# Last layer: FFN answers stored in slot order and gathered by token; the mixture's dispatch first on GpSimd

## The chip, the cores and the metric

One core of one Trainium2 chip runs the whole program. The metric is the device time of one launch in microseconds (us); three runs of the kernel before are given.

## The reference, cut to what matters

2048 tokens of 128 channels pass four layers; each does `x = x + s * silu(g)`, where `s` comes from an attention part and `g` from a feed-forward part, both of the normalised `x`. Only the last layer is touched. Its two parts each hold a mixture of experts with 8 experts and 2 experts for a token:

```
s part:  mix = sum over the 2 chosen of gate * (silu(t @ W1[e]) * (t @ W3[e])) @ W2[e]     # "the mixture"
g part:  h = t @ mlp1[e] + b1[e];  glu = min(h[even], 7);  lin = clip(h[odd], -7, 7)
         y = (glu * sigmoid(1.702 * glu) * (lin + 1)) @ mlp2[e] + b2[e]                    # "the FFN"
         g = t + sum over the 2 chosen of gate * y
```

## The kernel before, in words

Everything is float32. A mixture of experts is computed by slots: each token's row is written twice (once for each chosen expert) into a table in HBM (`xs3` for the FFN, `xs2` for the mixture) that is ordered by expert and padded to tiles of 128 slots. GpSimd does this with indirect DMAs of 128 rows, 32 scatters for each table ("the dispatch", class `Dispatch`, line L816). Behind its 128 channels a row in the table carries the number of its place in the answers' table, token + 2048 * choice (`n.rows_ids`, `n.t1_ids`); in `xs2` it carries its gate too.

Class `LastExperts` then walks through 78 tiles: 39 of the FFN (tile number t under 39), then 39 of the mixture (k = t - 39). The steps of a tile and their lines, which are those of the profile:

- SyncE loads the 128 rows of the tile (L3296), 8 tiles ahead;
- TensorE transposes them (`pe_turn`, L3317); ScalarE copies that out with the gain (L3377);
- TensorE multiplies by the first weights (`pe_first`, L3336); for the FFN, VectorE adds the bias and clips (`dve_sum`, L3427, L3429, L3430); ScalarE takes silu (L3391 for the FFN, L3394 for the mixture); VectorE multiplies (`dve_a`, L3441 or L3444);
- TensorE transposes the product (`pe_middle`, L3349), ScalarE copies it out (L3403), TensorE multiplies by the second weights (`pe_second`, L3359);
- VectorE writes the answer `y` into one of 28 buffers (`dve_y`, L3452 for the FFN, L3457 for the mixture);
- ScalarE makes whole numbers of the places that came with the rows (`back_to`, L3383), and GpSimd scatters the 128 answers to their places in `ys3` or `ys2` (L3493). Nothing but GpSimd issues indirect DMAs.

The order on each engine is written out by hand; in iteration t of the steady loop TensorE does middle(t-3), turn(t+3), second(t-4), first(t), and VectorE a(t-2), y(t-4), sum(t). All engines work strictly in order.

On GpSimd the two streams are interleaved: before the scatter of FFN tile t come two scatters of the mixture's dispatch (from t = 2 on), and after every odd tile GpSimd waits until what it has sent has landed:

```
take(send, 2)
...
if t % 2 and self.SEND <= t < self.SEND + NT:
    g.wait_ge(*self.sent.sent.at(2 * (t - self.SEND) + 1))
    g.wait_ge(*self.returned(t // 2))
```

The loads of the mixture's rows may start when all 32 dispatch scatters have landed. The loads of the FFN's answers by token (class `Back`, L839: 8 plain loads of 256 KB by SyncE) wait for the last FFN scatter; `FfnGate` on VectorE then forms `g` (L3638, L3641) and the parts of the end, interleaved with the mixture's tiles. After the last mixture scatter has landed, 8 loads bring the mixture's answers (L839), and `Ending` adds them and stores the output.

## Time and profile before

| | us |
|---|---|
| median of 3 runs | 922.22 (920.23 to 923.19) |
| the profiled execution, span from its first to its last instruction | 921.0 |
| span against the median of the runs | 1.2 less |
| TensorE busy over the span | 692.4 |
| VectorE busy | 595.3 |
| ScalarE busy | 399.3 |
| GpSimd busy | 292.5 |
| FFN's and mixture's tiles, first scatter to last | 718.0 to 904.6 |
| mean granted TensorE clock | 0.870 |

Times on the trace count from the span's start. A time that is no duration is such a place. The profile gives the execution's span; what the runs' own time holds beyond it is taken as the 1.2 us of the table. The granted clock is a share of 2.4 GHz, so 0.5 is 1.2 GHz. "Issue" as a releaser means that the profile shows nothing that the engine waited for; "remote" or "another core or an unknown queue" is a semaphore that rose by nothing on record just then.

### The profile page before, as it was taken

The page shows a single profiled execution, that of the slowest core. Times are in us where ns is not written, and L with a number is a line of the kernel's source. Part 1 is how long each engine was busy: PE and PEld are TensorE (multiplying, and loading weights), DVE is VectorE, ACT ScalarE, POOL GpSimd, SP SyncE. Part 2 cuts the span into 40 slices and gives each one's busy share as a digit, 9 for nine tenths or more (in the row PEclk, how much of TensorE's full clock was granted, in tenths as well). Part 3 has the DMA queues.
Part 4 walks back from the last instruction along what each step waited for, and adds up shares of the span by engine and source line. Part 5 has one row for each costly group of instructions (what it writes and reads, how often), then busy time and mean ns, then how long its engine had stood idle before and what let it go on. Part 6 is the DMA issues. An engine that isn't in the chain of part 4 may idle for free. (4 is left out here: it accounts for less than half of the span.)

```text
span 921.0 us, 14463 instructions
## 1 busy us (share of the span) xinstructions
PE 692.4 (75%) x4255; PEld 516.3 (56%) x4255; DVE 595.3 (65%) x1590; ACT 399.3 (43%) x990; POOL 292.5 (32%) x303
## 2 busy tenths in 40 slices
PE   4999866743979379328986988999976677749991
PEld 2999834632767248327875674656544444426560
DVE  4797487538688611286667567889947665636685
ACT  3201334534735123164444446767756333326660
POOL 1373143540000265300100002445410555665552
PEclk9999878865799779768997899999997699969996
DMA  9991001220100140319008431222100122112515
GB/s 286 244 281 77 1 27 44 68 69 0 47 0 1 11 47 9 93 51 391 1 1 156 124 86 34 75 78 73 53 25 17 48 61 60 57 54 57 163 58 141
DMA packets 79564, 72.97 MB, mean 79 GB/s; under 512 B 9618, under 2 KB 73885, under 8 KB 78977
## 3 DMA queue, kind: packets, MB, share of 16 engines
q1 hardware_dynamic: 68000, 57.56, 23.3%
q0 software_dynamic: 7072, 12.40, 5.2%
q10 hardware_dynamic: 4416, 2.10, 0.9%
q8 instruction: 37, 0.61, 0.3%
q14 instruction: 39, 0.31, 0.1%
HBM read 42.85 MB, written 27.46 MB: 76 GB/s over the span
## 5 line engine op out<-in xcount | busy, mean ns | idle before, releaser
L3493 POOL DMA_INDIRECT ys<-work,back_to x78 | 78.9, 1011 | 83.7 <-DVE work L3452 38.0
L3336 PE MATMUL banks<-weights,work 128*128 x156 | 91.6, 673 | 7.8 <-issue 6.2
L2535 DVE TENSOR_REDUCE work<-banks 128x2 f32<-128x512 f32 x128 | 83.5, 683 | 14.4 <-PE banks L2526 13.1
L3349 PEld LDWEIGHTS banks<-consts,work 128*128 128x128 f32 x156 | 21.8, 155 | 79.4 <-issue 52.5
L3359 PE MATMUL banks<-weights,work 128*128 x312 | 54.8, 303 | 5.4 <-DVE work L3452 3.2
L3349 PE MATMUL banks<-consts,work 128*128 128x128 f32 x156 | 34.3, 305 | 32.1 <-DVE work L3441 15.5
L816 POOL DMA_INDIRECT xs<-t,idx x48 | 49.1, 1023 | 28.7 <-DMA ys<-work,back_to 15.4
L2526 PE MATMUL banks<-work 96*128 96x256 bf16 x256 | 49.3, 277 | 9.1 <-DVE work L2535 6.0
L1196 POOL DMA_INDIRECT g<-rows,back_to x16 | 15.3, 958 | 120.4 <-DVE back_to L1922 115.8
L3359 PEld LDWEIGHTS banks<-weights,work 128*128 128x128 f32 x312 | 46.2, 213 | 8.1 <-issue 7.7
L2939 PE MATMUL banks<-work 99*128 99x256 bf16 x256 | 48.7, 275 | 1.7 <-issue 1.6
L3391 ACT ACTIVATE work<-work 128x256 f32<-128x256 f32 x39 | 16.2, 415 | 69.2 <-DVE work L3429 51.4
L3427 DVE TENSOR_TENSOR work<-banks,weights 128x512 f32<-128x512 f32 x39 | 27.0, 692 | 24.1 <-PE banks L3336 10.9
L816 POOL DMA_INDIRECT xs<-weights,idx x32 | 31.4, 982 | 28.2 <-PE banks L2939 25.7
L3033 ACT ACTIVATE tT<-banks 128x512 f32<-128x512 f32 x64 | 36.5, 598 | 7.5 <-PE banks L2939 5.2
L885 PE MATMUL banks<-consts,g 128*128 128x128 f32 x32 | 7.4, 427 | 41.3 <-DVE g L417 41.3
L2526 PEld LDWEIGHTS banks<-work 96*128 96x128 bf16 x256 | 20.8, 98 | 28.3 <-DVE work L2535 12.6
L3336 PEld LDWEIGHTS banks<-weights,work 128*128 128x128 f32 x156 | 25.8, 207 | 15.6 <-issue 14.8
L567 PE MATMUL banks<-consts,xn 128*128 128x128 f32 x48 | 11.7, 438 | 29.7 <-DVE xn L417 20.1
L3377 ACT ACTIVATE work<-banks,weights 128x128 f32<-128x128 f32 x74 | 30.6, 414 | 7.7 <-PE banks L3317 5.2
L3033 ACT ACTIVATE weights<-banks 128x512 f32<-128x512 f32 x48 | 28.5, 593 | 11.8 <-PE banks L2939 10.5
L1161 ACT ACTIVATE work<-banks,weights 128x320 f32<-128x320 f32 x32 | 16.3, 527 | 39.7 <-PE banks L1135 19.2
(508 smaller groups left out, 1946.1 us busy)
## 6 DMA issues: line engine op xcount, KB each, us to landing
weights<-in_w SPq DMA_DIRECT2D x1, 6668.0 KB, 19.6
weights<-in_w SPq DMA_DIRECT2D x1, 4569.5 KB, 33.8
work<-xs SPq DMA_DIRECT2D x62, 64.5 KB
weights<-in_r SPq DMA_DIRECT2D x1, 2950.5 KB, 26.5
xs<-zero SPq DMA_DIRECT2D x1, 2600.0 KB, 26.1
xs<-zero SPq DMA_DIRECT2D x1, 2580.0 KB, 33.5
work<-xs SPq DMA_DIRECT2D x39, 65.0 KB
weights<-in_w SPq DMA_DIRECT2D x1, 2124.5 KB, 12.1
```

The lines of the kernel that those rows point to most:

```text
L816: g.indirect_dma_start(self.table[:, :], bass.IndirectOffsetOnAxis(ap=idx[:, j, t:t + 1], axis=0), self.rows[:, t, :], None, **more).then_ ...
L1161: a.activation(self.hid[e % 2][:, f, :], n.bank(2 + f, cap), ACT.Gelu, bias=n.w1["b1"][:, 4 * e + f:4 * e + f + 1]).then_inc(*self.a.up())
L2526: ins = pe.matmul(ps[:, r * NS:(r + 1) * NS], q[0:self.ROWS, h * NS + r * 128:h * NS + r * 128 + 128], k[0:self.ROWS, h * NS:(h + 1) * NS] ...
L2535: v.tensor_reduce(self.mxb[:, 2 * h:2 * h + 2], self.n.bank(bank).rearrange("p (r n) -> p r n", r=2), AX, ALU.max, negate=True).then_inc(* ...
L2939: ins = pe.matmul(ps[:, kt * NS:(kt + 1) * NS], k[0:h.ROWS + 3, hd * NS + kt * 128:hd * NS + kt * 128 + 128], q[0:h.ROWS + 3, hd * NS:(hd ...
L3033: a.activation(h.PT[s % 8], bank(2 + s % 3), ACT.Exp, scale=float(np.float32(8.0) ** np.float32(-0.5))).then_inc(*h.exp.up())
L3336: pe.matmul(self.mid(t), self.hT[t % 4], w1[:, bass.ds(off * 4, 512)], start=True, stop=True).then_inc(*self.prod1.up())
L3349: ins = pe.transpose(self.mid(m)[:, 128 * f:128 * f + 128], self.ha[m % 4][:, 128 * f:128 * f + 128], self.c["ident"])
L3359: ins = pe.matmul(self.y_bank(m), self.at_[m % 4][:, 128 * f:128 * f + 128], w2[:, bass.ds(self.pe_off[m] * 2 + 128 * f, 128)], start=(f = ...
L3377: a.activation(self.hT[t % 4], self.turn_bank(t), ACT.Identity, scale=gain, bias=bias).then_inc(*self.xT.up())
L3427: v.tensor_tensor(hm, self.mid(t), n.r3["mlp1_b"][:, bass.ds(off * 4, 512)], ALU.add).then_inc(*self.sum.up())
L3493: g.indirect_dma_start(ys[:, :], bass.IndirectOffsetOnAxis(ap=n.back_to[:, t:t + 1], axis=0), self.yb[t % self.RETURNS], None, bounds_chec ...
```

## The change

- FFN answers no longer go to their tokens. Each tile is stored as it is, in slot order, into `ys3` (now 39 tiles) by a plain DMA of 64 KB: tiles 0 to 23 by SyncE, between its row loads, tiles 24 to 38 by ScalarE, five iterations behind. Each buffer's reuse waits for its store.
- GpSimd first issues all 32 scatters of the mixture's dispatch, and after every fourth waits until it has landed. Then it waits for all FFN stores, issues 32 gathers (2 choices x 16 blocks of 128 tokens) from `ys3` by the same slot numbers that placed the rows, and then the 39 scatters of the mixture's answers. No pause is set between those 71.
- `FfnGate` waits for the gathers of four token blocks at a time; the 8 plain loads (`Back` for the FFN) are gone.
- FFN rows carry no number any more: 128 elements instead of 129 a row, no `back_to` conversion for FFN tiles on ScalarE, and SyncE's row load no longer waits for one.

```diff
-        self.xs = [dt(f"xs{n}", (t * P, C + (1, 0, 2, 1)[n]), ...
-        self.ys = [dt(f"ys{n}", (t * P, C), ...) for n, t in enumerate((16, 32, 32, 32))]
+        self.xs = [dt(f"xs{n}", (t * P, C + (1, 0, 2, 0)[n]), ...
+        self.ys = [dt(f"ys{n}", (t * P, C), ...) for n, t in enumerate((16, 32, 32, 39))]
...
-    FFN, TILES, RETURNS, SEND, AHEAD = 39, 78, 28, 2, 3
+    FFN, TILES, RETURNS, PACE, AHEAD = 39, 78, 28, 4, 3
+    BY_SYNC = 24
...
+    def ffn_store(self, eng, t):
+        n = self.n
+        if t % 2 == 0 and t >= 14:
+            eng.wait_ge(*self.ffn_stored(t - 14))
+        eng.wait_ge(*self.y.at(t))
+        eng.dma_start(n.ys[3][t * P:(t + 1) * P, :], self.yb[t % self.RETURNS]).then_inc(*self.stored[t // 2 % 7].up())
...
@@ sp
             rows(t + 8)
+            if 0 <= t - 7 < self.BY_SYNC:
+                self.ffn_store(sp, t - 7)
@@ act_rest
             self.act_silu(t)
+            if self.BY_SYNC <= t - 5 < self.FFN:
+                self.ffn_store(self.scalar, t - 5)
@@ dve_y
-        if m % 2 == 0 and m >= self.RETURNS:
-            v.wait_ge(*self.returned((m - self.RETURNS) // 2))
+        u = m - self.RETURNS
+        if u >= 0 and (u % 2 == 0 if self.ffn(u) else u % 2):
+            v.wait_ge(*(self.ffn_stored(u) if self.ffn(u) else self.returned(u)))
@@ pool
-        for t in range(self.TILES):
-            if t >= self.SEND:
-                take(send, 2)
-            ...
+        for k in range(2 * NT):
+            take(send)
+            if k % self.PACE == self.PACE - 1:
+                g.wait_ge(*self.sent.sent.at(k))
+        for s in self.ffn_done():
+            g.wait_ge(*s)
+        for t in range(NT):
+            for j in range(2):
+                g.indirect_dma_start(self.ffn_rows[j][:, t, :], None, n.ys[3][:, :], bass.IndirectOffsetOnAxis(
+                    ap=n.routes[1][0][:, j, t:t + 1], axis=0)).then_inc(*self.fetched[t // 4].up())
+        for t in range(self.FFN, self.TILES):
+            k = t - self.FFN
+            if k % 2 == 0 and k >= 14:
+                g.wait_ge(*self.returned(t - 14))
             g.wait_ge(*self.told(t))
             g.wait_ge(*self.y.at(t))
...
-    n.run(Opening(n, norm, n.turn, mix, experts), gate, Later(ffn_got, experts.FFN + 16))
+    n.run(Opening(n, norm, n.turn, mix, experts), gate)
```

## Rows read from the trace of the kernel before

**Rows 1.** Stretches: busy us (x instructions) of each engine, TensorE's granted clock, DMA share.

```profile
732.00:803.00 71.00, 53.67 (x222) 30.99 (x222) 44.02 (x121) 24.94 (x96) 43.27 (x44) 0.93 0.21 60
803.00:825.00 22.00, 11.14 (x36) 5.96 (x36) 7.01 (x20) 4.55 (x16) 14.98 (x15) 0.70 0.20 58
837.00:857.00 20.00, 20.00 (x111) 13.43 (x110) 14.00 (x50) 14.63 (x64) 11.79 (x13) 1.00 0.26 68
```

**Rows 2.** Chain that ended last: start, us, what.

```profile
814.06 10.23 another core or an unknown queue
...
903.60 2.09 DMA ys<-work,back_to
```

**Rows 3.** Timeline of GpSimd: start, us, engine, line; in brackets idle before.

```profile
722.53 1.19 POOL L816 DMA_INDIRECT xs<-t,idx  x1 [0.70 <-POOL t L804]
...
732.15 0.97 POOL L816 DMA_INDIRECT xs<-t,idx  x1 [2.01 <-DMA ys<-work,back_to]
...
738.56 0.99 POOL L3493 DMA_INDIRECT ys<-work,back_to  x1 [0.30 <-issue]
741.78 0.97 POOL L816 DMA_INDIRECT xs<-t,idx  x1 [2.23 <-DMA ys<-work,back_to]
...
798.99 0.97 POOL L816 DMA_INDIRECT xs<-t,idx  x1 [0.31 <-issue]
...
803.39 1.00 POOL L3493 DMA_INDIRECT ys<-work,back_to  x1 [2.13 <-issue]
...
807.48 0.98 POOL L3493 DMA_INDIRECT ys<-work,back_to  x1 [0.30 <-issue]
...
821.65 0.98 POOL L3493 DMA_INDIRECT ys<-work,back_to  x1 [0.30 <-issue]
...
903.60 0.98 POOL L3493 DMA_INDIRECT ys<-work,back_to  x1 [0.30 <-issue]
```

**Rows 4.** Timeline of VectorE: answers y (L3452, L3457), biases (L3427).

```profile
731.47 0.29 DVE L3452 SCALAR_TENSOR_TENSOR work<-banks,weights 128x128 f32<-128x128 f32 x1 [0.58 <-PE banks L3359]
...
740.94 0.29 DVE L3452 SCALAR_TENSOR_TENSOR work<-banks,weights 128x128 f32<-128x128 f32 x1 [2.26 <-remote]
...
790.42 0.69 DVE L3427 TENSOR_TENSOR work<-banks,weights 128x512 f32<-128x512 f32 x1 [0.56 <-PE banks L3336]
...
796.77 0.69 DVE L3427 TENSOR_TENSOR work<-banks,weights 128x512 f32<-128x512 f32 x1
...
809.55 0.28 DVE L3452 SCALAR_TENSOR_TENSOR work<-banks,weights 128x128 f32<-128x128 f32 x1
...
824.42 0.29 DVE L3452 SCALAR_TENSOR_TENSOR work<-banks,weights 128x128 f32<-128x128 f32 x1 [10.37 <-remote]
...
835.62 0.29 DVE L3452 SCALAR_TENSOR_TENSOR work<-banks,weights 128x128 f32<-128x128 f32 x1 [0.63 <-issue]
...
837.08 0.35 DVE L3457 TENSOR_SCALAR work<-banks,gate_of 128x128 f32<-128x128 f32 x1 [0.38 <-issue]
...
901.49 0.35 DVE L3457 TENSOR_SCALAR work<-banks,gate_of 128x128 f32<-128x128 f32 x1
```

**Rows 5.** Timeline of TensorE: second multiplication of FFN tile 33.

```profile
810.07 0.66 PE L3359 MATMUL banks<-weights,work 128*128 x4
```

**Rows 6.** Timelines in layer 1: its gathers (L1196), TensorE L1144, VectorE L1186.

```profile
315.64 0.99 POOL L1196 DMA_INDIRECT g<-rows,back_to  x1 [115.83 <-DVE back_to L1922]
...
339.62 0.95 POOL L1196 DMA_INDIRECT t<-rows,back_to  x1 [0.30 <-issue]
...
333.12 2.96 PE L1144 MATMUL banks<-weights,work 128*128 128x128 f32 x24
...
343.87 0.68 DVE L1186 TENSOR_TENSOR work<-banks,weights 128x128 f32<-128x128 f32 x3 [12.14 <-remote]
```

**Rows 7.** Timeline of ScalarE: silu of tile 43, the mixture's fifth.

```profile
838.00 0.38 ACT L3394 ACTIVATE work<-banks 128x256 f32<-128x256 f32 x1 [0.45 <-issue]
```

**Rows 8.** DMA issues: engine, count, KB each, median us to landing.

```profile
out<-x SPq DMA_DIRECT2D x4, 256.0 KB, 2.3
```

More of the change, by code:

```diff
@@ L206, in __init__ @@
         tiles = (24, 1, 40, 40)
-        self.xs = [dt(f"xs{n}", (t * P, C + (1, 0, 2, 1)[n]), F32, kind="Internal").ap() for n, t in enumerate(tiles)]
-        self.ys = [dt(f"ys{n}", (t * P, C), F32, kind="Internal").ap() for n, t in enumerate((16, 32, 32, 32))]
+        self.xs = [dt(f"xs{n}", (t * P, C + (1, 0, 2, 0)[n]), F32, kind="Internal").ap() for n, t in enumerate(tiles)]
+        self.ys = [dt(f"ys{n}", (t * P, C), F32, kind="Internal").ap() for n, t in enumerate((16, 32, 32, 39))]
         self.rows = dt("rows", (TOK, C), F32, kind="Internal").ap()
@@ L3231, in setup @@
         self.row_in = [n.sig(f"expert_in{u}", 16) for u in range(8)]
-        self.row_out = [n.sig(f"expert_back{u}", 16) for u in range(self.RETURNS // 4)]
+        self.stored = [n.sig(s, 16) for s in ("back_ffn0", "back_ffn1", "back_ffn2", "back_ffn3", "parts_out0", "parts_out1", "parts_out2")]
+        self.row_out = [n.sig(f"expert_back{u}", 16) for u in range(7)]
+        self.fetched = [n.sig(f"full_in{q}", 16) for q in range(4)]
         self.to, self.xT_d = n.sig("expert_to"), n.sig("rows_early")
@@ L3264, in told, with pair, ffn_stored, returned @@
     def told(self, t):
-        return self.to.at(t if self.ffn(t) else 2 * t - self.FFN + 1)
-    def returned(self, g):
-        every = len(self.row_out)
-        return self.row_out[g % every].at(2 * (g // every) + 1)
-    def done(self, t):
-        groups = -(-t // 2)
-        return [self.returned(g) for g in range(groups - len(self.row_out), groups)]
+        return self.to.at(2 * (t - self.FFN) + 1)
+    def pair(self, sems, g, count):
+        every = len(sems)
+        return sems[g % every].at(2 * (g // every) + (1 if 2 * g + 1 < count else 0))
+    def ffn_stored(self, t):
+        return self.pair(self.stored, t // 2, self.FFN)
+    def returned(self, t):
+        return self.pair(self.row_out, (t - self.FFN) // 2, self.TILES - self.FFN)
+    def ffn_done(self):
+        return [self.ffn_stored(t) for t in range(2 * (self.FFN // 2) - 12, self.FFN, 2)]
+    def done(self):
+        return [self.returned(t) for t in range(self.TILES - 13, self.TILES, 2)]
+    def ffn_store(self, eng, t):
[4 more added lines that the diff above has]
+        eng.dma_start(n.ys[3][t * P:(t + 1) * P, :], self.yb[t % self.RETURNS]).then_inc(*self.stored[t // 2 % 7].up())
+    def ffn_fetched(self, t):
+        return self.fetched[t // 4].at(7)
     def offset(self, eng, t):
@@ L3636, in gate_rows @@
         n, v, gates = self.n, self.vector, self.n.routes[1][1]
-        v.wait_ge(*self.got.done(t))
+        v.wait_ge(*self.got(t))
         v.scalar_tensor_tensor(out=n.g[:, t, :], in0=self.rows[0][:, t, :], scalar=gates[:, 0, t:t + 1], in1=n.xn[:, t, :],
@@ L3738, in layer3 @@
     sent2 = Dispatch(n, "2", n.t1_ids, n.xs[2], 0, 2, [n.cleared[2].at(0), mix.placed.at(1)], ids=n.t1_ids[:, :, C], gates=n.routes[0][1])
-    experts = LastExperts(n, [n.heads.pass2.at(111), sent3.done()], route, mix, sent2, [n.heads.out.at(7)])
+    xt = n.xT[:, :, :].rearrange("p b n -> p (b n)")[:, 0:NT * C]
+    ffn_rows = [a.rearrange("p (t c) -> p t c", c=C) for a in (xt, n.tT[:, :])]
+    experts = LastExperts(n, [n.heads.pass2.at(111), sent3.done()], route, mix, sent2, [n.heads.out.at(7)], ffn_rows)
     softmax.experts = experts
@@ L3744, in layer3 @@
     n.turn = Turn(n, n.t1, lambda q: n.tT[:, q * 512:(q + 1) * 512], norm.done, n.w3["ln2_g"], n.w3["ln2_b"], banks=(0, 2, 0, 2))
-    xt = n.xT[:, :, :].rearrange("p b n -> p (b n)")[:, 0:NT * C]
-    ffn_rows = [a.rearrange("p (t c) -> p t c", c=C) for a in (xt, n.tT[:, :])]
-    ffn_got = Back(n, ffn_rows, n.ys[3], experts.done(experts.FFN), "ffn")
-    gate = FfnGate(n, ffn_rows, ffn_got, sent2.done(), 32, 2)
-    n.run(Opening(n, norm, n.turn, mix, experts), gate, Later(ffn_got, experts.FFN + 16))
+    gate = FfnGate(n, ffn_rows, experts.ffn_fetched, sent2.done(), 32, 2)
+    n.run(Opening(n, norm, n.turn, mix, experts), gate)
     rows = [n.work[:, i * 2048:(i + 1) * 2048].rearrange("p (t c) -> p t c", c=C) for i in range(2)]
-    got = Back(n, rows, n.ys[2], experts.done(experts.TILES), "mix", both=True)
+    got = Back(n, rows, n.ys[2], experts.done(), "mix", both=True)
     n.run(got)
```

26 lines of the change are left out of this document (10 added, 16 removed).

## The prediction

> **What bounds the kernel now.** I read the page first, then the table by stretches, the chain that ended last, and the timelines of the engines in the last layer. The page has TensorE at 75% of the span, but the change sits where that figure says little: the 186 us in which 78 tiles go through. By stretches, TensorE is solid (20.00 of 20 us) only from 837 to 857, in the mixture; in the FFN, 732 to 803, it is busy 53.67 of 71 us and VectorE 44.02, and from 803 to 825 hardly half of the time [rows 1]. The chain goes through one hole of 10.23 us at 814.06, and ends over the last scatter (903.60), its landing, the loads and the end [rows 2].
>
> The timelines say what makes the holes. FFN answers numbered from the end of the stage (835.62 is tile 38) are tile 5 at 731.47, tile 8 at 740.94, tile 32 at 809.55, tile 33 at 824.42 [rows 4]. Where nothing hinders, the biases of tiles 29 and 32, at 790.42 and 796.77, are three tiles apart: 2.12 us a tile. But tile 5 to tile 38 took 104.2 us, 3.16 a tile: 34 us of holes. Tile 33 shows them best: TensorE's multiplication for it ran at 810.07 and lasted 0.66 us [rows 5], yet VectorE, which waits for that alone, started at 824.42. TensorE's release reached it 13.7 us late. In the meantime GpSimd issued scatters without a pause, from 803.39 to 822.63, twelve of them from 807.48 to 821.65 at 14.17 / 11 = 1.288 us each [rows 3]. The small hole before tile 8 (2.26 us) lies at the end of a burst of six, 732.15 to 739.55, and closes 1.4 us after it [rows 3, 4]. Layer 1 has the same: 20 gathers from 315.64, 24.0 / 19 = 1.262 us each; TensorE's group that ends at 336.08 releases VectorE only at 343.87, after the last gather's end at 340.57 [rows 6]. So I read: when indirect DMAs are issued back to back for longer than about 5 us (after a pause of 2.2) or about 16 us (after a long rest: in layer 1 the group that starts at 333.12 is 17.5 us into the burst), TensorE's releases come late until the burst is over. That is an inference from coincidence; the rows don't name a mechanism.
>
> **The change part by part.**
>
> *FFN stage.* Out go 39 scatters and their waits; GpSimd issues only the dispatch. A group of four takes 3 x 1.288 + 0.97 = 4.8 us and then waits for its landing, about 2.2 us as at 739.55 to 741.78 [rows 3]: 7.1 us a group. The dispatch begins at 722.53 now, behind two scatters that are gone, so I let it begin at 720.5; with 8 groups and under 1 us for the conversion halfway it ends near 778, where its last scatter now starts at 798.99 [rows 3]. The bursts stay just below the 5 us. I take 0.5 us of hole for each of 8 groups; below, nothing; above, the pace of before while the dispatch lasts. A free tile I take at 2.2, a little over the 2.12. Tile 38's answer: 731.5 + 33 x 2.2 + 4 = 808; bounds 731.5 + 33 x 2.12 = 801.5, and 731.5 + 16 x 2.89 + 17 x 2.2 = 815, where 2.89 is the pace of tiles 5 to 32 (78.1 / 27) [rows 4]. Before: 835.6.
>
> *Stores.* 39 plain DMAs, on SyncE behind a row load whose successor isn't needed for some 8 tiles, on ScalarE (14.63 of 20 us busy even in the mixture [rows 1]) behind an answer that is already there: nothing. The 39 conversions that ScalarE loses were hidden too, as are the 4-byte shorter rows. SyncE stands at the first mixture load until the dispatch has landed; that load is wanted at iteration 36, near 790, so it has 10 us to spare. The last store counts: ScalarE issues it after silu(43), which ended 838.38 - 835.62 = 2.8 us after tile 38's answer [rows 4, 7], 0.3 for the issue, 2.3 for the landing (256 KB there, 64 KB here) [rows 8]. GpSimd's first gather starts at 808 + 5.4 = 813.4.
>
> *GpSimd's queue after that.* 32 gathers at 1.262 = 40.4 us [rows 6]: first mixture scatter at 853.8. Then 39 scatters, starts 38 x 1.288 = 48.9 apart at the best [rows 3]: last one at 902.7, before 903.60. So GpSimd alone, which had slack, becomes the bound; from the last scatter's start to the end are 921.0 - 903.6 = 17.4 us [rows 2], unchanged: span 920.1. The loads saved in the mixture (8 x 256 KB) and the conversions gain nothing there.
>
> *TensorE in that burst.* The answers are needed at 853.8 + 1.288k; unhindered they would come at 809.7 + 1.695k, one tile after tile 38 (64.41 / 38, 837.08 to 901.49 [rows 4]). The slack is 44 us at k = 0 and 28.6 at k = 38. The buffers (28) make y(67) wait for the first pair of scatters, until about 858.5, 1 us over its own time: nothing. But the queue is busy without a pause, and here the holes come back. Free until 813.4 + 16 = 829: 12 tiles. From then a tile takes 13 us (between four releases of some 2.9 us each as estimated from the burst, 11.6, and the 14.9 from tile 32 to 33 [rows 4]): 14 tiles at 853.8. GpSimd scatters those in 18 us while 1.5 more come, and catches up at about 874 with 15.5 of 39. There it must wait, the burst ends, the releases come 1.8 us later (822.63 to 824.42), and TensorE sets the pace: 23.5 x 1.695 = 39.8. Last scatter at 874 + 1.8 + 39.8 = 915.6 instead of 903.6: +12.0. Span 933, time 934 with the 1.2 us between span and median. I take 934.
>
> Bounds of this term: if the burst costs TensorE less than the 28 us of slack, nothing (span 920); if no tile at all passes after the 12th, GpSimd catches up at 853.8 + 12 x 1.288 = 869.3 and 27 tiles follow: 869.3 + 1.8 + 45.8 = 916.9, only 1.3 more. The price is small because it is only the difference in pace: a tile that isn't ready when the queue comes to it is done later at 1.695 instead of 1.288.
>
> VectorE: `FfnGate`'s first row waits for 8 gathers, landed near 826, and stands at iteration 58, later than that; the fourth quarter (856) stands behind y(67). Nothing.
>
> **The rivals.**
>
> *A: the forecast.* 934.
>
> *B: TensorE's releases aren't held in this burst, or for less than 28 us in all.* Then GpSimd's queue sets the end: 920.1 + 1.2 = 921.3 with the FFN's end at 808; at its lower bound 801.5 it is 914.8, at 815 it is 928.3. For it: the layer-1 burst let TensorE run freely for 16 us, and the holes before fall at bursts, which may be caused by the landings that GpSimd waits for. Against it: the hole at 814 has no such wait. It ends faster than before where tile 38's answer comes before 806. This rival has a page too: the Trainium skill, "TensorE: Matmul & The Clock Gate", section "The cost: per-tile semaphore tail", has a multiplication's increment follow it within some 50 ns, one after another at 26 ns; by that rule no release is ever microseconds late, and this rival's 921.3 is the time. The row at 824.42 disagrees by 13.7 us.
>
> *C: faster, the other side, as one mechanism: short bursts leave the FFN stage without holes.* Tile 38 at 801.5 moves GpSimd's queue 6.5 us ahead. With B it gives 914.8; with A it gives 927.5. It decides the sign only with B, at the 806 above.
>
> *D: the FFN stage isn't helped.* The holes belong to the stage and not to GpSimd (the pace stays at 2.89 to the end): tile 38 at 731.5 + 33 x 2.89 = 827, all 19 us later than forecast: 940 without A's stall, 953 with it. For it: 6-bursts and 4-bursts differ little. Against: from 837 to 857, with a scatter each 1.7 us and pauses between, there is no hole: TensorE is busy 20.00 us of 20 [rows 1].
>
> **How the numbers follow.** A 0.53, B (with C's part of it) 0.30, D 0.12, something that I don't see 0.05. What a measurement of this kernel can tell from no change is 0.3%, 2.8 us: 919.5 to 925. Faster holds half of B, where the FFN ends before 806, and the unseen: 0.20. Same holds the other half of B: 0.15. Slower: 0.65. The range runs from 915 (B with C) to 945 (A with the FFN's upper bound gives 941, D begins at 940); beyond lie less than 2 in 10. A's own range is 927 to 941.
>
> **What would show it.** Right: the dispatch ends near 778; FFN answers 2.2 to 2.4 us apart and tile 38 near 808; GpSimd's 32 gathers without a gap from 813 to 854; VectorE's answers of the mixture 1.7 us apart for 16 us and then holes of over 5 us that end with the burst, TensorE's clock at 0.5 in them; GpSimd with pauses in the last 40 us. Wrong: GpSimd without a pause up to the last scatter (B), or FFN holes as before (D). The weakest step is the length of a stalled tile and how soon the stall begins; the FFN's end moves the result one for one.

## The result, and the profile after

The changed kernel takes 934.98 us (median of 4 runs, 932.96 to 939.11), the kernel before 922.49 us on the same chip: a ratio of 1.0165, with a 95% interval of 1.0117 to 1.0212. The change makes it slower by 12.5 us. Forecast were 934 us and a loss of 12. The profiled execution took 934.72 us, its span is 933.4 (before: 921.0).

The number is right, and only a part of it for the reason given. Against the kernel before, the profiled execution gains 5.7 us before the last layer's first answer (710.8 to 711.2 instead of 716.9; not forecast), gains 29.9 us from tile 0's to tile 38's answer (88.8 us instead of 118.7; forecast 27.6), and loses 48.2 us from there to the last scatter's start (116.2 us instead of 68.0; forecast 39.6). The rest of the way is 0.2 shorter. -5.7 - 29.9 + 48.2 - 0.2 = +12.4 us.

The table by stretches, of the changed kernel (busy us and instructions of TensorE, its weight loads, VectorE, ScalarE and GpSimd, then granted clock and DMA share), shows where the 48 us are:

```profile
712.00:800.00 88.00, 75.61 (x333) 44.98 (x333) 62.61 (x183) 37.09 (x116) 33.02 (x36) 0.93 0.27 77
800.00:810.00 10.00, 10.00 (x55) 6.73 (x54) 5.65 (x20) 6.74 (x29) 3.87 (x4) 1.00 0.33 86
810.00:854.00 44.00, 10.83 (x29) 5.00 (x27) 3.44 (x12) 3.48 (x12) 33.47 (x35) 0.61 0.18 51
860.00:914.00 54.00, 50.04 (x253) 33.35 (x253) 38.89 (x115) 34.61 (x140) 30.04 (x30) 0.93 0.20 59
```

In the FFN stage TensorE is busy 86% of the time, against 76% in [rows 1]. From 810 to 854 TensorE, VectorE and ScalarE nearly stand, and only GpSimd works. Afterwards the mixture runs again. The DMA share in the hole (0.18) is lower than on either side of it (0.33 and 0.20).

GpSimd's timeline of the changed kernel, as in [rows 3]:

```profile
714.12 1.03 POOL L816 DMA_INDIRECT xs<-t,idx  x1 [0.37 <-POOL t L804]
...
765.20 0.97 POOL L816 DMA_INDIRECT xs<-t,idx  x1 [0.30 <-issue]
805.09 1.00 POOL L3519 DMA_INDIRECT xT<-ys,idx  x1 [38.92 <-DMA ys<-work]
...
844.12 0.95 POOL L3519 DMA_INDIRECT tT<-ys,idx  x1 [0.30 <-issue]
845.38 1.02 POOL L3527 DMA_INDIRECT ys<-work,back_to  x1 [0.30 <-issue]
...
853.16 0.98 POOL L3527 DMA_INDIRECT ys<-work,back_to  x1 [0.31 <-issue]
861.33 0.98 POOL L3527 DMA_INDIRECT ys<-work,back_to  x1 [7.19 <-ACT back_to L3408]
...
916.20 0.98 POOL L3527 DMA_INDIRECT ys<-work,back_to  x1 [0.30 <-issue]
```

The dispatch is over at 765, GpSimd then idles for 38.92 us until the last FFN answer is stored, and from 805.09 to 854.14 it sends 32 gathers and 7 scatters without a pause, 48.07 / 38 = 1.265 us each (the gathers alone 1.26). The eighth mixture answer isn't there: it waits 7.19 us. VectorE's timeline of the changed kernel, as in [rows 4] (tiles 0, 5, 38, 39, 42, 43, 44, 45, 46, 47 and 77):

```profile
711.21 0.28 DVE L3478 SCALAR_TENSOR_TENSOR work<-banks,weights 128x128 f32<-128x128 f32 x1
...
724.94 0.28 DVE L3478 SCALAR_TENSOR_TENSOR work<-banks,weights 128x128 f32<-128x128 f32 x1
...
800.04 0.29 DVE L3478 SCALAR_TENSOR_TENSOR work<-banks,weights 128x128 f32<-128x128 f32 x1 [0.63 <-PE banks L3382]
...
801.50 0.35 DVE L3483 TENSOR_SCALAR work<-banks,gate_of 128x128 f32<-128x128 f32 x1 [0.38 <-PE banks L3382]
...
806.62 0.35 DVE L3483 TENSOR_SCALAR work<-banks,gate_of 128x128 f32<-128x128 f32 x1 [0.69 <-issue]
...
810.16 0.35 DVE L3483 TENSOR_SCALAR work<-banks,gate_of 128x128 f32<-128x128 f32 x1 [2.39 <-issue]
...
818.74 0.35 DVE L3483 TENSOR_SCALAR work<-banks,gate_of 128x128 f32<-128x128 f32 x1 [7.45 <-issue]
...
839.77 0.35 DVE L3483 TENSOR_SCALAR work<-banks,gate_of 128x128 f32<-128x128 f32 x1 [19.89 <-remote]
...
860.15 0.35 DVE L3483 TENSOR_SCALAR work<-banks,gate_of 128x128 f32<-128x128 f32 x1 [19.21 <-issue]
...
861.20 0.34 DVE L3483 TENSOR_SCALAR work<-banks,gate_of 128x128 f32<-128x128 f32 x1
...
914.09 0.35 DVE L3483 TENSOR_SCALAR work<-banks,gate_of 128x128 f32<-128x128 f32 x1
```

The first hole (2.39 us, before tile 43) opens some 3 us into the burst, and the three tiles 44, 45 and 46 take 8.6, 21.0 and 20.4 us. TensorE's own timeline says who is late:

```profile
814.31 0.71 PE L3382 MATMUL banks<-weights,work 128*128 x4 [2.41 <-issue]
815.36 1.55 PE L3359 MATMUL banks<-weights,work 128*128 x2 [0.34 <-issue]
819.93 0.69 PE L3372 MATMUL banks<-consts,work 128*128 128x128 f32 x2 [3.03 <-DVE work L3469]
820.41 0.42 PE L3340 MATMUL banks<-consts,work 128*128 128x128 f32 x1
826.35 1.22 PE L3382 MATMUL banks<-weights,work 128*128 x4 [5.51 <-ACT work L3426]
827.40 2.07 PE L3359 MATMUL banks<-weights,work 128*128 x2
840.99 0.69 PE L3372 MATMUL banks<-consts,work 128*128 128x128 f32 x2 [11.52 <-issue]
841.47 0.42 PE L3340 MATMUL banks<-consts,work 128*128 128x128 f32 x1
851.56 1.22 PE L3382 MATMUL banks<-weights,work 128*128 x4 [9.67 <-issue]
...
862.03 1.06 PE L3382 MATMUL banks<-weights,work 128*128 x4
```

and ScalarE's:

```profile
846.13 0.38 ACT L3417 ACTIVATE work<-banks 128x256 f32<-128x256 f32 x1 [16.16 <-remote]
851.02 0.39 ACT L3426 ACTIVATE work<-banks 128x256 f32<-128x256 f32 x1 [4.51 <-remote]
854.52 0.46 ACT L3400 ACTIVATE work<-banks,weights 128x128 f32<-128x128 f32 x1 [3.12 <-remote]
```

TensorE does one second multiplication (L3382) for each answer, in order. Tile 47's answer starts at 861.20, before the one at 862.03 has begun, so the last one before it, at 851.56, is tile 47's; 826.35 is then tile 46's and 814.31 tile 45's. Tile 45's ends at 815.02, and VectorE starts on it at 839.77, 24.8 us late. Tile 46's ends at 827.57 and is taken at 860.15, 32.6 us late. Paired in the same way, the first multiplication (L3359) that ends at 816.91 has its silu (L3417) at 846.13, 29.2 us late; the turned middle (L3372) of 820.62 is taken at 851.02, the turned rows (L3340) of 820.83 at 854.52, 30.4 and 33.7 us late. At the start of the burst the delay is small: tile 43's answer comes 2.0 us after its product, tile 44's 8.9. So the releases form a queue that grows.

The other way there is no delay: ScalarE's copy at 851.02 ends at 851.41, and TensorE starts on it at 851.56. So it is what TensorE releases that comes late, to VectorE and to ScalarE alike. A tile has four such releases, and from 839.77 to 860.15 they come 3.5 to 6.4 us apart: 20.4 / 4 = 5.1 us each. At 860.15, 6 us after the burst, what is left of the queue comes nearly at once (tile 47's answer follows 1.05 us after tile 46's).

TensorE's ends are modelled in the profile, so these rows alone don't say whether the array's work or its semaphore is late. The Trainium skill says the same of the ends ("Perfetto Trace Analysis", section "Tensor Engine Instruction (MATMUL, LD_WEIGHTS)"): the reported end is computed from the instruction's size and not observed. TensorE had started on four later multiplications, from 827.40 to 851.56, before VectorE took the one of 826.35; that speaks for the semaphore and doesn't prove it.

### The profile page after: what moved, and what is told of

It reads as the page before. It is cut to its first block and busy times, and to the rows that moved or that the text cites. A ratio compares the mean times of both kernels' runs of the same rounds, so it can differ in the third digit from the quotient of the medians.

```text
span 933.4 us, 14335 instructions
## 1 busy us (share of the span) xinstructions
PE 692.4 (74%) x4255; PEld 515.2 (55%) x4255; DVE 592.3 (63%) x1590; ACT 398.4 (43%) x951; POOL 283.3 (30%) x294
## 5 line engine op out<-in xcount | busy, mean ns | idle before, releaser
L3359 PE MATMUL banks<-weights,work 128*128 x156 | 90.5, 665 | 9.6 <-issue 8.3
L2535 DVE TENSOR_REDUCE work<-banks 128x2 f32<-128x512 f32 x128 | 82.9, 681 | 13.1 <-PE banks L2526 11.4
L3382 PE MATMUL banks<-weights,work 128*128 x312 | 54.1, 300 | 18.5 <-issue 12.1
L3372 PEld LDWEIGHTS banks<-consts,work 128*128 128x128 f32 x156 | 21.1, 151 | 83.0 <-issue 55.8
L3372 PE MATMUL banks<-consts,work 128*128 128x128 f32 x156 | 34.0, 302 | 35.2 <-issue 13.4
L3382 PEld LDWEIGHTS banks<-weights,work 128*128 128x128 f32 x312 | 44.9, 207 | 22.3 <-issue 21.5
L3483 DVE TENSOR_SCALAR work<-banks,gate_of 128x128 f32<-128x128 f32 x39 | 13.6, 350 | 65.4 <-issue 39.6
L1196 POOL DMA_INDIRECT g<-rows,back_to x16 | 15.4, 961 | 120.7 <-DVE back_to L1922 116.1
L3527 POOL DMA_INDIRECT ys<-work,back_to x39 | 39.5, 1014 | 32.6 <-issue 15.5
L3452 DVE TENSOR_TENSOR work<-banks,weights 128x512 f32<-128x512 f32 x39 | 27.0, 691 | 20.4 <-PE banks L3359 10.5
L3417 ACT ACTIVATE work<-banks 128x256 f32<-128x256 f32 x39 | 15.0, 384 | 52.4 <-remote 33.2
L3426 ACT ACTIVATE work<-banks 128x256 f32<-128x256 f32 x78 | 29.4, 377 | 17.3 <-remote 8.0
L3359 PEld LDWEIGHTS banks<-weights,work 128*128 128x128 f32 x156 | 25.1, 201 | 18.5 <-issue 17.2
## 6 DMA issues: line engine op xcount, KB each, us to landing
weights<-in_w SPq DMA_DIRECT2D x1, 4569.5 KB, 23.5
```

The source lines that it names most:

```text
L2535: v.tensor_reduce(self.mxb[:, 2 * h:2 * h + 2], self.n.bank(bank).rearrange("p (r n) -> p r n", r=2), AX, ALU.max, negate=True).then_inc(* ...
L3359: pe.matmul(self.mid(t), self.hT[t % 4], w1[:, bass.ds(off * 4, 512)], start=True, stop=True).then_inc(*self.prod1.up())
L3372: ins = pe.transpose(self.mid(m)[:, 128 * f:128 * f + 128], self.ha[m % 4][:, 128 * f:128 * f + 128], self.c["ident"])
L3382: ins = pe.matmul(self.y_bank(m), self.at_[m % 4][:, 128 * f:128 * f + 128], w2[:, bass.ds(self.pe_off[m] * 2 + 128 * f, 128)], start=(f = ...
L3426: a.activation(self.at_[m % 4], self.mid(m)[:, 0:256], ACT.Copy).then_inc(*self.aT.up())
L3452: v.tensor_tensor(hm, self.mid(t), n.r3["mlp1_b"][:, bass.ds(off * 4, 512)], ALU.add).then_inc(*self.sum.up())
```

## The experiments

A time below without an interval is that of a single execution, a ratio compares with the kernel before as run on the same chip, and all places and stretches in a trace are of one profiled execution each. Stretches are counted from tile 0's answer where executions are compared, because that answer lay anywhere between 709.9 and 723.2 us in the 14 profiled executions of this study. The kernel before has tile 38's answer 118.7 us after tile 0's, the last scatter 186.7 after it, and the end 204.1 after it. The changed kernel has 88.8, 205.0 and 222.2.

**1. No gathers at all.** Does the hole belong to the gathers?

```
-        for s in self.ffn_done():
-            g.wait_ge(*s)
-        for t in range(NT):
-            for j in range(2):
-                g.indirect_dma_start(self.ffn_rows[j][:, t, :], None, n.ys[3][:, :],
...
-        v.wait_ge(*self.got(t))
```

> The changed kernel without its 32 gathers (the FFN stage's answers are stored, but not fetched by token, so the last sum reads other numbers). Theory of the held releases: with no transfers back to back on GpSimd there is no stall. Tile 38's answer at about 800 us, then 39 mixture tiles at the 1.69 us a tile that the kernel before showed over the same tiles (835.6 to 901.5), so tile 77's answer at 866, the last scatter at 868, the span 885 and the time about 887 us; no joint idle time of TensorE, VectorE and ScalarE over 3 us between 800 and 866. Rival, the holes belong to the turn from the FFN's tiles to the mixture's and come wherever it is: holes of 8 us and more stay after 805 us, tile 77's answer after 885 and the time over 905 us.

Measured: 887.62 us. Tile 38 at +87.0, tile 77 63.7 us later, the last scatter at +152.9. The table of this run by stretches, where the changed kernel had its hole:

```profile
810.00:854.00 44.00, 43.14 (x235) 29.02 (x234) 32.66 (x103) 31.89 (x132) 25.98 (x27) 1.00 0.28 74
```

TensorE is busy 43.14 of 44 us. So the hole isn't the stage's. The stores, and the conversions and waits that left with the scatters, cost nothing that can be seen here. The 32 gathers cost 205.0 - 152.9 = 52 us.

**2. The same bytes, loaded by SyncE.** Traffic, or GpSimd?

```
+            if 46 <= t < 54:
+                for k in range(4 * (t - 46), 4 * (t - 46) + 4):
+                    sp.dma_start(self.ffn_rows[k % 2][:, k // 2, :], n.ys[3][k * P:(k + 1) * P, :])...
```

> The changed kernel with the 32 gathers replaced by 32 plain loads of the same 64 KB each from the same table into the same buffers, issued by SyncE, four for each tile from about the time at which the gathers began (rows come in slot order, so the last sum reads other numbers). Theory of the held releases by GpSimd's work: the same bytes without GpSimd cost nothing, tile 77's answer at about 866 and the time about 887 us. Rival, the transfers' traffic holds the engines, not GpSimd: joint idle time of 8 us and more while the loads run, and a time of 900 to 935 us.

Measured: 900.72 us; tile 0's answer came at 723.2, 7.4 us later than in run 1 already. The last scatter is at +158.5, 5.6 us after that of run 1; 2.2 us of these lie ahead of tile 38's answer, before the loads, and 3.4 behind it. The stretch in which the 32 loads were issued:

```profile
820.00:839.00 19.00, 18.26 (x98) 12.07 (x97) 11.77 (x41) 13.09 (x55) 10.79 (x11) 1.00 0.56 160
```

160 GB/s and a DMA share of 0.56, three times that of the hole, and TensorE is busy 96% of the time. The rival "traffic" falls: the time lies at the lower end of what it expected, but without its idle stretches.

**3. The same 32 plain loads, issued by GpSimd.** Any work of GpSimd, or only transfers by an index?

```
-                g.indirect_dma_start(self.ffn_rows[j][:, t, :], None, n.ys[3][:, :], ...)
+        for k in range(2 * NT):
+            g.dma_start(self.ffn_rows[k % 2][:, k // 2, :], n.ys[3][k * P:(k + 1) * P, :])...
```

> The changed kernel with the 32 gathers replaced by 32 plain loads of 64 KB each, issued back to back by GpSimd itself (rows in slot order, so the last sum reads other numbers). If what holds TensorE's releases is that GpSimd prepares transfers of any kind, the holes of 8 us and more stay while these 32 are issued, and by how long GpSimd takes for one (no row shows a plain transfer of this engine; between 0.1 and 1.3 us) the time lies between 890 and 935 us. If only transfers by an index do it, there is no hole before the first mixture scatter, and what remains is the catching up of the scatters: with 5 us or less of it, about 887 to 893 us.

Measured: 903.64 us, over the 887 to 893 expected if only transfers by an index hold TensorE, because catching up took 19.4 us and not 5. The time alone decides nothing here; the trace does. This run holds both cases, one behind the other. From 806.76 GpSimd issued the 32 plain loads back to back (0.53 us each), and from 824.00 it caught up with 16 scatters by an index, 19.41 / 15 = 1.294 us each:

```profile
806.00:824.00 18.00, 18.00 (x100) 12.12 (x99) 12.40 (x45) 12.99 (x55) 16.94 (x32) 1.00 0.57 153
824.00:846.00 22.00, 11.17 (x45) 6.24 (x43) 2.91 (x9) 5.42 (x20) 15.81 (x16) 0.73 0.20 58
```

```profile
837.74 0.35 DVE L3483 TENSOR_SCALAR work<-banks,gate_of 128x128 f32<-128x128 f32 x1 [8.02 <-issue]
846.91 0.35 DVE L3483 TENSOR_SCALAR work<-banks,gate_of 128x128 f32<-128x128 f32 x1 [7.84 <-remote]
```

While GpSimd is busy 94% of the time with plain transfers, TensorE runs without a hole for 18 us (1.63 us a tile). In the scatters the first hole is there within 5 us (3.54 us, before 829.04), and tiles 52 to 55 took 22.1 us. The profile puts the 32 plain loads on the same DMA queue as the transfers by an index (q0, software_dynamic: 1.98 MB from 806 to 824), so it isn't the queue either. GpSimd being busy isn't it; transfers by an index back to back are.

**4. Scatters alone, no pause.** The kernel before with the dispatch first, then all 78 answers by token without a pause; no gather in the program's last layer.

```
+        for k in range(2 * NT):
+            take(send)
+            if k % 4 == 3:
+                g.wait_ge(*self.sent.sent.at(k))
         for t in range(self.TILES):
-            if t >= self.SEND:
-                take(send, 2)
...
-            if t % 2 and self.SEND <= t < self.SEND + NT:
-                g.wait_ge(*self.sent.sent.at(2 * (t - self.SEND) + 1))
-                g.wait_ge(*self.returned(t // 2))
```

> The kernel before with only GpSimd's order changed: the mixture's 32 dispatch scatters go first, in groups of 4 (as in the changed kernel), and then the answers of all 78 tiles are scattered by token one after the other with no pause; no plain store and no gather. The dispatch ends about 55 us after tile 0's answer, with some 23 tiles waiting, and catching up with them takes scatters back to back. Theory of the held releases (any transfers by an index, scatters too, back to back over about 5 us): right after the dispatch TensorE, VectorE and ScalarE stand for holes of 8 to 20 us a tile until GpSimd has sent what is ready (23 x 1.27 = 29 us, so only one or two tiles in that time), tile 38's answer about 113 us after tile 0's instead of the 88.8 of the changed kernel. Rival, reads by an index, the gathers, do it and scatters do not: no such hole, tile 38's answer 89 us after tile 0's.

Measured: 929.96 us, tile 38 at +121.3, the last scatter at +192.1. The stretch of the burst, which lasted from 779.81 to 818.81:

```profile
780.00:820.00 40.00, 14.52 (x47) 7.11 (x45) 8.85 (x24) 5.64 (x20) 29.97 (x30) 0.66 0.18 54
```

Tiles 25 to 30 took 44.1 us. Writes by an index do what reads do.

**5. The dispatch without its groups**, in the changed kernel.

```
-    FFN, TILES, RETURNS, PACE, AHEAD = 39, 78, 28, 4, 3
+    FFN, TILES, RETURNS, PACE, AHEAD = 39, 78, 28, 64, 3
```

> The changed kernel with the mixture's 32 dispatch scatters back to back, not in groups of 4. Theory: a burst of 32 x 1.27 = 41 us that meets the first FFN tiles, so holes of 8 to 20 us from about 5 us after its start until its end; tile 5's answer later than 735, some 6 tiles in the 41 us instead of 17, so tile 38's answer about 25 us later against tile 0's than the 88.8 us of the changed kernel (114), and the time 945 to 965 us. Rival, the groups cost only time and no hole needs them: tile 38's answer 80 to 89 us after tile 0's, the time 925 to 935 us.

Measured: 964.76 us, tile 38 at +112.0 (so 23 us later than in the changed kernel). The stretch:

```profile
729.00:764.00 35.00, 18.19 (x56) 9.45 (x54) 9.69 (x26) 5.07 (x15) 25.60 (x28) 0.70 0.23 72
```

The groups of 4 are worth 23 us of the FFN stage, most of its gain: without them tile 38 comes only 6.7 us sooner after tile 0 than in the kernel before.

**6. Gathers and scatters in groups of 4.** As many transfers by an index, with pauses.

```
+            if t % 2:
+                g.wait_ge(*self.fetched[t // 4].at(3 if t % 4 == 1 else 7))
...
+            if k % 4 == 3 and k < 32:
+                g.wait_ge(*self.returned(t))
```

> The changed kernel with its 32 gathers and the first 32 mixture scatters in groups of 4, the last transfer of each group waited for. Theory of the held releases by a long burst: the stall disappears, though there are as many transfers. The gathers take 8 groups of about 7.1 us from 805 to 862 us, and tiles 43 to 66 come at about 1.8 us each meanwhile (tile 66's answer at about 852). Then the scatters in groups of 4 pace the end, since 28 answers fit: 32 x 1.78 = 57 us and 7 x 1.27, so the last scatter at about 928 and the time about 946 us. Rival, every gather costs the other engines its share wherever it stands: tile 66's answer later than 875.

Measured: 941.14 us. Tile 66's answer came at 853.4 (expected 852), the last scatter at 922.37 (928). The stretch in which the 32 gathers went:

```profile
803.00:858.00 55.00, 49.34 (x245) 30.45 (x243) 31.98 (x101) 33.76 (x140) 31.38 (x32) 1.00 0.28 71
```

TensorE is busy 90% of the time with the same 32 gathers, at 2.00 us a tile. The stall has turned into GpSimd's queue: 43 us lie between tile 77's answer and the last scatter, which is at +212.4 (changed kernel: +205.0).

**7. The row width.** Did the 4 bytes less a row win the 5.7 us before the last layer?

```
+        self.xs = [... C + (1, 0, 2, 1)[n] ...]      # zero fill, dispatch and loads with it
```

> The changed kernel with the FFN stage's table of rows back at 129 values a row (512 bytes to 516 in its zero fill, its scatters and its loads, and the ids written again), all else as changed. The profiled execution of the changed kernel reached tile 0's answer of the last layer at 711.2 us, 5.7 us before the kernel before it (716.9). Theory that the row width did this, through a shorter zero fill at the start: tile 0's answer back at about 717 us and a time of about 940 us, 1.006 of the changed kernel and 1.02 of the kernel before. Rival, it is one execution's chance or comes from elsewhere: tile 0's answer at about 711 us and the time at 935 us, 1.0165 of the kernel before.

Measured: 937.76 us (4 runs, 934.13 to 940.25), 1.0142 of the kernel before (1.0092 to 1.0192). Tile 0's answer at 716.2 us, but the intervals of this kernel and of the changed one overlap for the most part. Over all profiled executions, tile 0's answer lies at 715.0 on average in the 7 with 512 bytes a row (709.9 to 723.2) and at 716.4 in the 7 with 516 (711.1 to 719.1). A difference of 1.4 in a spread of 13 isn't shown; the 5.7 us look like one execution's chance. From tile 0's answer to the end this run took 221.9 us, the changed kernel 222.2: the stage repeats within 0.3 us where the part before it doesn't.

**8. Five attempts to beat both kernels.** The first keeps the changed kernel and sends the gathers last, when TensorE is done; `FfnGate`'s pieces and the last sums go behind the tiles:

```
-        for t in range(NT): ...       ahead of the loop over the mixture's scatters
+        for t in range(NT): ...       behind it
-    gate = FfnGate(n, ffn_rows, experts.ffn_fetched, sent2.done(), 32, 2)
+    gate = FfnGate(n, ffn_rows, experts.ffn_fetched, sent2.done(), 32, 34)
```

> The changed kernel with the 32 gathers behind the 39 mixture scatters in GpSimd's queue, and the gates of the FFN's answers moved to the end of the program, each quarter of them followed by the sum of its quarter with the mixture's rows. Theory: the burst no longer meets work of TensorE, so it costs its 32 x 1.27 = 41 us on GpSimd and no more. Tile 77's answer 155 us after tile 0's and the last scatter 157, the last gather's start 198 after tile 0's answer, the end some 12 us after it (its landing, one pair of gate rows, silu, three parts and the sum of the last quarter, the store), so about 210 us after tile 0's answer against 222 of the changed kernel: about 922 us, the time of the kernel before within 0.5%. Rival, the gathers cost the same 48 us wherever they stand: about 935 us.

Measured: 934.09 us, 1.0148 (1.0074 to 1.0222). Tile 77 at +158.3, and the gathers met no work of TensorE, but the last starts at +201.8 and the end came 15.7 us later, not 12: VectorE had the sum of the third quarter still ahead of the fourth. Moving the burst behind TensorE's work doesn't help if the burst is then alone on the path.

The others go back to the kernel before and change only the order and the pauses of its 110 transfers. Dispatch first as in run 4, and answers in groups of 4 as far as tile 53:

```
+            if t % 4 == 3 and t < 54:
+                g.wait_ge(*self.returned(t // 2))
```

> As the kernel before with only GpSimd's order changed (the mixture's dispatch first in groups of 4, then the answers of all tiles by token, no stores and no gathers), and the answers' scatters of tiles 0 to 53 also in groups of 4 with a wait for the last one's landing, the rest without a pause. Theory of the held releases by bursts over 5 us: no stall in the FFN stage, tile 38's answer about 89 us after tile 0's, tile 77's about 66 us later, so 155 after tile 0's. GpSimd does 110 transfers: the dispatch in 55 us after tile 0's answer, then 1.78 us each (7.1 a group) until TensorE is done, 53 of them by then, and the last 25 at 1.27 us, so the last scatter about 184 us after tile 0's answer (186.7 in the kernel before, 205.0 in the changed one), and a time 3 to 6 us under the kernel before, about 0.995 of it. Rival, the queue's length alone sets it (no part for the pauses): 110 x 1.27 = 140 us and then the wait for tile 77's answer, the last scatter 160 us after tile 0's answer and a time of about 895 us.

Measured: 933.97 us, 1.0143 (1.0079 to 1.0207), where 0.995 was expected. Tile 38 came at +90.0, as expected, but the last scatter at +195.4 instead of +184. Then VectorE stood behind an instruction of `FfnGate` that waits for the FFN's answers, which now come back later:

```profile
853.17 0.35 DVE L3639 SCALAR_TENSOR_TENSOR g<-xT,gates,xn 128x128 f32<-128x128 f32 x1 [10.32 <-DMA tT<-ys]
```

and the part without pauses began 24 scatters before the end, while TensorE still had tiles: 4 tiles in 19.8 us. Both are faults of this kernel; what each costs wasn't measured. The next one avoids them, with a short wait for each pair in place of the groups, and `FfnGate` later:

```
+            if t % 2 and t > 2:
+                g.wait_ge(*self.returned(t // 2 - 1))
```

> The kernel before with the mixture's dispatch first in groups of 4, then the answers' scatters by token without stores and gathers; no full pause between the scatters, but before the second scatter of each pair GpSimd waits for the landing of the pair before (about 2.9 us after that pair's last start, so 0.3 us of waiting for every two scatters, 1.45 us a scatter). The FFN's gates and the loads of its answers stand 10 and 4 tiles later in the queues, so that no engine waits for them ahead of the tiles. Theory 1, any wait breaks the burst: TensorE is not held, tile 38's answer 89 us after tile 0's, tile 77's 155, GpSimd's scatters begin 58 us after tile 0's answer and reach tile 77 at 58 + 78 x 1.45 = 171 us; a time of 906 us, 0.984 of the kernel before. Theory 2, what counts is how much of the time GpSimd works, and 0.3 us in 2.9 is not enough: holes as in the run without pauses, tile 38's answer 110 us or more after tile 0's, and a time at or over 922 us.

Measured: 923.35 us (10 runs), 0.9996 (0.9952 to 1.0040). Tile 38 at +99.3, between the two theories, and the last scatter at +189.0; 906 us were expected by the first theory. Then the kernel before with this wait from tile 18 on and nothing else:

```
+            if t % 2 and t >= self.SEND + NT:
+                g.wait_ge(*self.returned(t // 2 - 1))
```

> The kernel before with one wait more: from tile 18 on, when the dispatch is over and GpSimd has fallen behind, it waits before the second scatter of each pair for the landing of the pair before, so that it sends at 1.49 us a scatter with short waits and not at 1.29 without any. Theory (the hole of 10 us at 814 in the kernel before is the held release of a burst of scatters): the hole is gone, tile 38's answer 108 to 112 us after tile 0's (118.7 in the kernel before), tile 77's about 68 us after that, and the last scatter at about 180 us after tile 0's answer against 186.7, so a time of about 915 us, 0.993 of the kernel before. Rival, the hole is not GpSimd's doing or the waits cost what the hole did: tile 38's answer 115 us or more after tile 0's, and a time of 922 us or more.

Measured: 916.03 us (12 runs) against 916.76 of the kernel before on that chip, 0.9993 (0.9962 to 1.0024), where 0.993 was expected. Tile 38 came at +101.2 instead of +118.7 and tile 77 at +165.0 instead of +184.6, so the hole of [rows 2] was GpSimd's burst, and a short wait for each pair removes it. But the last scatter is at +186.1, as before (186.7). In the table TensorE is solid, and in GpSimd's timeline the pairs go on 21 us past tile 77's answer (876.1):

```profile
819.00:875.00 56.00, 54.80 (x296) 36.58 (x293) 42.43 (x129) 39.52 (x161) 30.56 (x31) 1.00 0.34 95
```

```profile
892.35 0.98 POOL L3495 DMA_INDIRECT ys<-work,back_to  x1 [0.30 <-issue]
894.08 0.98 POOL L3495 DMA_INDIRECT ys<-work,back_to  x1 [0.74 <-DMA ys<-work,back_to]
895.36 0.98 POOL L3495 DMA_INDIRECT ys<-work,back_to  x1 [0.30 <-issue]
897.23 0.98 POOL L3495 DMA_INDIRECT ys<-work,back_to  x1 [0.89 <-issue]
```

The whole hole was gone, 20 us of TensorE's time were won, and the time stayed: GpSimd's queue was the bound right behind. But the added waits lengthened that queue themselves, and not evenly:

```profile
831.00:854.00 23.00, 22.71 (x125) 15.29 (x124) 16.45 (x50) 16.89 (x70) 10.18 (x11) 1.00 0.55 153
```

```profile
844.60 0.98 POOL L3495 DMA_INDIRECT ys<-work,back_to  x1 [3.11 <-DMA ys<-work,back_to]
```

A pair takes 3.0 us at the end, but the five pairs from 831.50 to 854.40 took 22.9 us, nearly 8 more than 15. There GpSimd waited 1.5 to 3.1 us for each landing, in a stretch that also has the 8 loads of the FFN's answers (issued from 833.7 to 839.7) and a DMA share of 0.55. That those loads delayed the landings is likely and not shown. Without the 8 us the last scatter would be at about +178, an estimate, near the +180 expected. Last, 8 dispatch scatters first and then one with each answer, so that neither waits for the other:

```
+        for k in range(8):                    the groups of 4, as above
         for t in range(self.TILES):
+            if t < 2 * NT - 8:
+                if t:
+                    g.wait_ge(*self.sent.sent.at(7 + t))
+                take(send)
+            elif t % 2:
+                g.wait_ge(*self.returned(t // 2 - 1))
```

> Built from what the runs showed, to beat both kernels: answers scattered by token as in the kernel before, no stores and no gathers. GpSimd sends 8 dispatch scatters in two groups of 4, then for each of 24 tiles one dispatch scatter and the scatter of one answer, the dispatch scatter waiting for the landing of the dispatch scatter before it (2.9 us a pair, 0.3 of it waiting), then the rest of the answers in pairs that wait for the pair before (1.49 us a scatter). The FFN's gates stand 10 tiles later in the queues. The dispatch is over about 14.5 + 24 x 2.95 = 85 us after tile 0's answer. Theory: short waits keep TensorE nearly free (99 us from tile 0's to tile 38's answer and 1.9 us a mixture tile, as in the run with such waits), so tile 77's answer about 168 us after tile 0's and the last scatter 170 to 175, against 186.7 in the kernel before: a time of 905 to 911 us, 0.982 to 0.988 of it. Rival, 0.3 us of waiting in 2.9 holds TensorE as much in this stage as no waiting: tile 38's answer 110 us or more after tile 0's, and a time of 920 us or more.

Measured: 920.19 us (12 runs), 1.0025 (0.9996 to 1.0055), the last scatter at +188.1. Where dispatch and answers alternated, GpSimd was busy 69% of the time, and the rival held; in the mixture the theory did:

```profile
736.00:780.00 44.00, 22.91 (x71) 11.88 (x69) 14.37 (x40) 8.73 (x31) 30.29 (x33) 0.67 0.18 54
...
838.00:902.00 64.00, 61.22 (x326) 40.50 (x324) 40.37 (x130) 42.26 (x173) 35.58 (x37) 1.00 0.34 95
```

None of the nine kernels here that do the whole computation beats the kernel before.

**What they say together.** Set the tiles' pace against the rate of transfers by an index in the same stretch, both counted in the traces:

| stretch | us per transfer | us per tile |
|---|---|---|
| changed kernel, FFN tiles 5 to 20 | 1.74 | 2.32 |
| kernel before, FFN tiles 5 to 20 (six at a time) | 1.70 | 2.83 |
| kernel before, FFN tiles 24 to 38 (15 in a row among them) | 1.71 | 3.53 |
| groups of 4, mixture tiles 43 to 66 | 1.70 | 2.00 |
| no gathers, mixture tiles 42 to 77 | 1.68 | 1.63 |
| before with pair waits, FFN tiles 23 to 38 | 1.66 | 2.33 |
| dispatch first with pair waits, FFN tiles 23 to 38 | 1.66 | 2.88 |
| alternating, FFN tiles 5 to 20 | 1.52 | 4.27 |
| scatters alone, FFN tiles 25 to 30 | 1.47 | 8.82 |
| changed kernel, mixture tiles 44 to 46 | 1.48 | 20.7 |

The free pace is 2.24 us in the FFN (changed kernel, tiles 20 to 38, 40.38 / 18) and 1.63 in the mixture (no gathers). The mean rate alone doesn't decide: at 1.70 and 1.71 us the kernel before has 2.83 us a tile with six in a row and 3.53 with fifteen in a row, and groups of four cost 2.32. Where at most six go in a row and the mean is 1.66 us or more, the tiles take 1.6 to 2.9 us. The last three rows, 4 to 21 us a tile, all hold rows of ten and more, and their means include the pauses: inside such a row one transfer follows the other in 1.27 to 1.34 us. So about one such transfer in 1.7 us, in short groups, is the fastest rate seen here at which TensorE kept working; a threshold wasn't measured.

110 x 1.7 is 187 us, and the kernel before (186.7), pair waits (186.1 and 189.0) and the alternating order (188.1) all took about that from tile 0's answer to the last scatter. That they lie so close isn't a law: scatters alone took 192.1 and groups of four 195.4, the last 38 scatters of the kernel before follow TensorE's own pace (1.73 us each), and with pair waits some 8 us went into slow landings. The changed kernel has only 103 transfers, but a gather can't start before the last FFN answer is stored, and GpSimd loses 38.92 us there.

## Why the prediction was right, and where it wasn't

**The held releases (its inference from coincidence).** Right, and that transfers by an index in long rows cause them is now shown: runs 1 to 6 rule out the stage, the bytes, GpSimd's load and the direction of the transfer. That the release and not the array's work is late stays an inference. As forecast the granted clock is 0.5 in the holes (0.50 from 842 to 851). Its thresholds don't hold as given: here the holes began 3 us into a burst after 39 us of rest, where it expected 16 us from the burst in layer 1 [rows 6], and in run 3 the first hole opened 1.5 us into the scatters, behind 17 us of plain transfers. What let TensorE run 16 us into the burst of layer 1 wasn't tested, and stays open.

**FFN stage.** Forecast 76.5 us from tile 5 to tile 38 (731.5 to 808), measured 75.1. The dispatch took 51.1 us from its first start to its last, somewhat less than the 57.5 forecast for the whole of it. Rival D falls. Rival C's bound, tile 38 70.0 us after tile 5, wasn't reached either.

**Stores and conversions at nothing.** Right: the first gather came 5.05 us after tile 38's answer (forecast 5.4), and run 1 shows free tiles.

**GpSimd's queue.** Right: 1.26 us a gather (1.262 taken), first mixture scatter 40.3 us after the first gather (40.4), 17.2 us from the last scatter to the end (17.4).

**TensorE in the burst: the mis-sized term.** The forecast was 12 free tiles, then 13 us a tile, GpSimd catching up with 15.5 tiles after 60.6 us of burst, the releases 1.8 us later. Measured: the holes begin after 3 us; 21 us a tile once full; 7 tiles when GpSimd catches up after 49.1 us; the next answer 6.0 us later and the next scatter 7.2. Then 31 tiles follow at 54.87 / 31 = 1.77 us instead of 23.5 at 1.695. The stalled tile was costed as four releases of 2.9 us; it has four, of 5.1. The loss from tile 38 to the last scatter was 8.6 us larger than forecast. Most of that isn't the length of a stalled tile: 7 instead of 15.5 tiles through cost only about 1.3 us (7.5 more at 1.695 us, but 11.4 us less of catching up), for the reason that the forecast gave, that a tile that isn't ready costs only the difference of the paces. The wait from the burst's end to the next scatter, 7.2 us instead of 1.8, cost 5.4, and the pace behind it, 1.77 instead of 1.695 over 31 tiles, 2.3; an earlier first gather gave 0.4 back. The 1.3 us by which the forecast bounded the case "no tile passes" left out both.

**What hid it.** The term was 8.6 us too small, the FFN stage gave 2.3 more than forecast, and the profiled execution was 5.7 us early, most likely by chance. That the parts cancel to within 1 us of 934 is luck. Counted from tile 0's answer the change costs 222.2 - 204.1 = 18.1 us, while the medians say 12.5, with an interval of 10.8 to 19.6 (0.0117 and 0.0212 of 922.5). The 18.1 lies inside that interval, and it leans on a single execution of the kernel before (the 204.1). Which of the two is nearer wasn't settled; run 7's 17.8 and its own interval of 8.5 to 17.7 don't settle it.

**Rival B** falls: the releases are held. The Trainium skill's rule behind it ("TensorE: Matmul & The Clock Gate", section "The cost: per-tile semaphore tail") gives some 26 ns for each increment; the rows at 839.77 and 846.13 have 24.8 and 29.2 us, so here the measurement decides against it.

## What to carry to other kernels

Price a queue of transfers by an index twice: by what it takes on its own engine (1.27 us each here) and by what it takes from the others when there is no pause in it (tiles of 20 us here; with pauses the queue itself took 1.7 us each). Swapping scatters for later gathers saves transfers but sets a barrier, and the idle time ahead of the barrier is queue time lost: 7 transfers saved, 39 us given away. When a wait on one engine is removed and the time stays, look at how far the next engine's queue runs on behind the last result; that distance (21 us in the kernel with pair waits) says what was hidden. And a wait that spares one engine is paid on another: its price is the landing time, which isn't the same everywhere (3.0 us a pair, but 4.6 in the stretch with the FFN's loads).

## What was not expected of the hardware

Plain transfers issued by GpSimd back to back for 17 us (0.53 us each, 153 GB/s) and plain loads by SyncE at 160 GB/s left TensorE alone, while transfers by an index at 51 GB/s held it to 25% of the time (10.83 of 44 us). In the hold only what TensorE releases is late, to both engines that wait for it: 2.0 and 8.9 us at its start, 25 to 34 us for the releases from 839.77 to 860.15. ScalarE's release to TensorE took 0.15 us (851.41 to 851.56). The granted clock of TensorE falls to 0.61 over the stall, so that part of each stalled tile runs near the 1.2 GHz level (1.22 us for the second multiplication at 851.56, 0.61 outside the stall). Why such transfers hold TensorE's releases, no run here shows.
